# GNN layer: all of ScalarE's column copies behind the second eviction and the root

## The diff under test

The copies of an iteration stood in two halves: one behind the eviction of the attributes (and so ahead of the eviction of `h1`), one at the iteration's end behind the root. Now all of them stand at the iteration's end. Their number, their shapes and the registers they use are the same.

```diff
-                def columns(c):
+                def columns():
 
                     if cols is not None:
                         p0, p1, m, x, y = cols
-                        half = (p1 - p0) // 2
-                        for p in range(p0 + c * half, p0 + (c + 1) * half):
+                        for p in range(p0, p1):
                             act.activation(xcol[LISTS[y][1] * H:(LISTS[y][1] + 1) * H, x, p:p + 1],
                                            node_in[H:P, bass.ds(col_rows[p - p0], 1)], ACT.Copy)
...
-                columns(0)
                 if opens:
                     act.wait_ge(s_l1, i + 1)
                     act.activation(h1[:, 0:n], ps_l1[:, 0:n], ACT.Relu, bias=bias1[:, 1:2]).then_inc(s_h1, 1)
...
                 if early and early[1] == 6:
                     act.wait_ge(s_evar, early[0] + 1)
                     root_step(P, 0, TILES).then_inc(s_eroot, 1)
-                columns(1)
+                columns()
```

## The computation

```python
h = jnp.maximum(_layernorm(x, axis=-1), 0.0)
# in the layer, with h as its x, and row, col = src, dst:
msg = jnp.concatenate([h[row], edge_attr], axis=1)
msg = _mlp(msg, ...)       # relu(@w0+b0), relu(@w1+b1), relu(@w2+b2), layernorm, @wo+bo
agg = jax.ops.segment_sum(msg, col, num_segments=12500)
z = jnp.concatenate([h, agg, u[batch]], axis=1)
out = x + (h + _mlp(z, ...))
```

## Baseline

| | before |
|---|---|
| time, median of 3 | 1953.16 us |
| profiled execution's own time | 1955.89 us |
| its span | 1954.0 us |
| PE busy | 1460.4 us (75%) |
| DVE busy | 1411.7 us (72%) |
| ACT busy | 1125.6 us (58%) |
| POOL (GpSimd) busy | 1439.5 us (74%) |
| column copies on ACT, L636 | 3840, 384.6 us |
| mean granted TensorE clock | 0.937 |

### One profiled run, no edit

How to read it: one execution, slowest core, us unless ns; L and a number is a source line. 1 busy time by engine, 2 the same in 40 slices (tenths; PEclk the granted TensorE clock), 3 DMA queues, 4 the chain that set the end, 5 groups by cost and what they waited for, 6 DMA issues and landing times.

```text
span 1954.0 us, 49280 instructions
## 1 busy us (share of the span) xinstructions
PE 1460.4 (75%) x7536; PEld 824.0 (42%) x7536; DVE 1411.7 (72%) x8182; ACT 1125.6 (58%) x5197; POOL 1439.5 (74%) x1524
## 2 busy tenths in 40 slices
PE   2478888578777778777778778778777877777775
PEld 1245555334444344434444444444444444444443
DVE  7467777478777677877776777777776777777774
ACT  5235555257666657657656656656656656665651
POOL 7777777777777777777777777777777777777760
PEclk9789999789999999999989899999999999998987
DMA  6622222722222222222222222222222222222210
GB/s 187 141 48 59 59 59 53 44 55 61 56 56 59 57 55 56 60 61 60 55 61 55 55 66 55 55 62 59 55 60 55 56 61 61 55 66 54 62 40 13
DMA packets 179593, 119.59 MB, mean 61 GB/s; under 512 B 42462, under 2 KB 153431, under 8 KB 179255
## 3 DMA queue, kind: packets, MB, share of 16 engines
q0 software_dynamic: 48128, 49.33, 13.4%
q1 hardware_dynamic: 130983, 66.55, 13.1%
q10 hardware_dynamic: 144, 0.63, 0.1%
HBM read 106.56 MB, written 6.40 MB: 58 GB/s over the span
## 4 chain that ended last, share of the span: by engine, by line
POOL 44%; issue 20%; SPq 14%; PE 11%; ACT 4%; DVE 3%; DMA 2%; POOLq 0%; DVEq 0%; ACTq 0%
POOL hrow L559 44%; SPq L451 9%; SPq L447 2%; PE agg L1221 2%; PE l L1203 2%; PE l L1157 2%; PE l L1213 1%; ACT node_in L679 1%; DMA arow<-in_edge_attr_dram 1%; ACT h L684 1%; PE agg L1230 1%; SPq L436 1%; ACT h L643 1%; SPq L381 1%; PE tb L1147 1%
## 5 line engine op out<-in xcount | busy, mean ns | idle before, releaser
L559 POOL DMA_INDIRECT hrow<-h_tab,src_tab x1444 | 1373.7, 951 | 440.3 <-issue 439.4
L636 ACT ACTIVATE xcol<-node_in 64x1 f32 x3840 | 384.6, 185 | 7.5
L936 DVE TENSOR_SCALAR onehot<-iota,dst_tab,rstd 128x64 f32<-128x64 f32 x1564 | 373.3, 335 | 0.8 <-issue 0.7
L670 ACT ACTIVATE h<-l,w 128x512 f32<-128x512 f32 x196 | 134.4, 686 | 408.7 <-PE l L1213 366.8
L1157 PE MATMUL l<-h,w 128*128 128x512 f32 x392 | 223.1, 651 | 160.3 <-ACT h L684 160.3
L1188 PE MATMUL ta<-ident,hrow 128*128 128x128 f32 x742 | 131.8, 303 | 162.6 <-DMA hrow<-h_tab,src_tab 125.6
L1221 PE MATMUL agg<-onehot,cen 128*64 128x64 f32 x3128 | 228.3, 227 | 9.1 <-DVE onehot L936 9.0
L906 DVE COPY xcol<-node_in 64x1 f32 x1280 | 166.6, 149 | 92.2 <-issue 90.6
L914 DVE RECIPROCAL st<-st 128x8 f32<-128x8 f32 (+1 forms) x198 | 40.3, 204 | 266.9 <-ACT st L340 262.0
L1203 PE MATMUL l<-xT,w 128*128 128x512 f32 x392 | 232.1, 678 | 0.0
L1237 PE MATMUL l<-h,w 128*128 128x512 f32 x392 | 224.2, 654 | 0.0
(11 more groups left out here) (188 smaller groups left out, 1725.3 us busy)
## 6 DMA issues: line engine op xcount, KB each, us to landing
arow<-in_edge_attr_dram SPq DMA_DIRECT2D x195, 256.0 KB
own<-h_tab SPq DMA_DIRECT2D x2560, 0.2 KB
hrow<-h_tab,src_tab POOLq DMA_INDIRECT x1444
node_in<-zeros SPq DMA_DIRECT2D x1, 3328.0 KB, 25.0
xn<-in_x_dram SPq DMA_DIRECT2D x3, 1024.0 KB, 11.5
h_tab<-hn SPq DMA_DIRECT2D x3, 1024.0 KB
out_dram<-natf SPq DMA_DIRECT2D x10, 256.0 KB, 2.3
nat<-in_src_dram SPq DMA_DIRECT2D x1, 768.0 KB
```

Source lines behind the costliest of these rows:

```text
L559: pool.indirect_dma_start(out=to, out_offset=None, in_=table, in_offset=bass.IndirectOffsetOnAxis(ap=indices(j)[0:n, :], axis=0)).then_inc ...
L636: act.activation(xcol[LISTS[y][1] * H:(LISTS[y][1] + 1) * H, x, p:p + 1], node_in[H:P, bass.ds(col_rows[p - p0], 1)], ACT.Copy)
L936: last = nc.vector.tensor_scalar(onehot[:, j, q, :], iota[:, :], dst_tab[:, bass.ds(i * CPG - CPG + q // 2, 1), q % 2:q % 2 + 1], rstd[:, ...
```

## A guess before measuring

It took GpSimd's back-to-back gathers to bound about 64% of the span, with compute 8 groups behind near 630 us. About 27 us from slower iterations, plus perhaps a few from dense node steps, gave 1980 us, range 1954 to 2012 us.

## Timing with the edit

The edit hardly moved the run time (+0.31%).

| | before | after |
|---|---|---|
| time, median of 10 runs each | 1953.13 us | 1960.09 us (1957.1 to 1961.45) |
| ratio | | 1.0031, 95% interval 1.0022 to 1.0040 |
| profiled execution's own time | 1955.89 us | 1959.85 us |
| its span | 1954.0 us | 1957.9 us |
| PE / DVE / ACT / POOL busy | 1460.4 / 1411.7 / 1125.6 / 1439.5 us | 1425.9 / 1418.8 / 1103.2 / 1439.3 us |

The times and ratios given for the experiments leave out slow executions, of which the first experiment has one (2313.86 us) and the second one (2697.95 us).

A forecast was written before the change was run, and what follows sets the result against it.

The forecast's parts named there:

- h1 and the root gain next to nothing: ScalarE ahead of h1: the first half of the copies lay in a gap, with 0.31 us of waiting for TensorE left.
- h2 starts 1.2 to 1.4 us later: ScalarE's h2 eviction: behind 12 or 14 more copies it starts 1.2 to 1.4 us later.
- An iteration grows to about 9.3 us, against 9.5 us of gathers: Unhindered compute iteration: grows from 8.1 to about 9.3 us, so the slack against GpSimd's 9.5 us a group nearly goes.
- base of 8.1 us: Compute iteration before the change: about 8.1 us, from making up 8 groups in some 385 us, 630 to 1016 us.
- The compute engines were then the full 8 groups behind: Near 630 us: compute was 8 groups behind GpSimd, held up by SyncE, and caught up later, near 1016 us.
- The term of 27 us: From group 56 on: 140 iterations at 9.3 us end at 1932 us, not near 1905 us, about 27 us more.
- The strongest way to the other side: Smaller lag at 630 us, gather waits hide the later h2, kernel stays at 1953 us; chance 0.18 for within 0.2%.

The follow-up runs named there:

- the first experiment: The changed kernel with the old order of the copies put back in iterations 35 to 66 alone; 1956.56 us, ratio 1.0014.
- the second one: The kernel before with the new order of the copies in iterations 179 to 193 alone; 1956.57 us, ratio 1.0013.

## Afterwards

### Why the prediction was right in its direction and wrong in its size

**The cause of the outcome.** The change moves 12 or 14 copies of some 0.1 us each out of a gap of ScalarE into the place ahead of the h2 eviction. TensorE's transposes of h2, and behind them the next group's first layer, start that much later: TensorE's wait for h2 (the output of the third layer, which ScalarE evicts) rose from 47.5 to 258.6 us. An iteration that is behind the gathers took 7.86 us with 24 copies and now takes 8.92 to 9.14 us. GpSimd needs about 9.54 us a group, so most of this is hidden. Two things are not. One is the last iterations with copies, the very last (193) above all, behind whose late h2 nothing is left to make it up (the new order in iterations 179 to 193 alone: 1956.6 us, ratio 1.0013). The other is lag, the time by which the h1 eviction of a group starts behind the end of the group's last gather: it is 41 us at iteration 35, the old order makes it up by group 83, and the new one has not made it up near the end (12.5 us against 7.5 us at group 179). With the old order put back in iterations 35 to 66 alone the ratio was 1.0014; with it put back in iterations 179 to 193 alone it was 0.9997. The loss of 1.0031 (interval 1.0022 to 1.0040) needs the new order at the end, and the lag adds to it only there; how much either part weighs is less sure, as the intervals of the first two of these runs reach up to 1.0022 and 1.0023. In the profiles the last h1 comes 3.8 us later: 1.2 us of that is lag at group 193 (11.0 against 9.8 us), and 2.7 us lie between the h1 of group 193 and the next (10.38 against 7.66 us), of which the late copies are 1.3 us and a stretch at TensorE's lower clock the rest. The other 3 us of the 7 us between the medians are not located: the profiled execution of before took 1955.89 us, 2.8 us over its median.

**"h1 and the root gain next to nothing" from the earlier place being empty: right.** ScalarE now waits 1.39 us for TensorE ahead of h1 where it waited 0.17 us. In total it waited 238.7 us there, against 55.7 us before.

**"h2 starts 1.2 to 1.4 us later": right.** From h1 to h2 it was 2.12 us and is 3.42 us with 24 copies.

**"An iteration grows to about 9.3 us, against 9.5 us of gathers": right in size.** From group 59 at 644.0 us to group 195 at 1911.9 us it is 9.32 us an iteration. That it came out so well is in part luck. Its base of 8.1 us was worked out from a lag of 8 groups that was not there; the trace's own unhindered iterations happen to lie near it (7.86 us with 24 copies). From group 39 to 67, where before was behind the gathers, it took 8.94 us on average (445.6 to 696.1 us), since TensorE waited 15.8 us for attributes that came late, in 15 waits, and 5.1 us for the rows of own tiles. TensorE near 626 us of before:

```profile
626.81 0.42 PEld L1147 LDWEIGHTS tb<-ident,arow 128*128 128x128 f32 x4 [1.75 <-DMA arow<-in_edge_attr_dram]
626.82 0.66 PE L1147 MATMUL tb<-ident,arow 128*128 128x128 f32 x4 [0.93 <-DMA arow<-in_edge_attr_dram]
```

After the change the iterations at the full clock take 8.92 to 9.14 us with 24 copies and mostly 9.29 to 9.57 us with 28, 9.12 us over all kinds. Of the 100 from 39 to 139, 14 took over 10.4 us, each with a stretch in which TensorE's clock was at the lower of its two levels (from 614.4 to 625.6 us the granted clock was 0.85, and the same 36 matmuls kept TensorE busy 8.17 us, against 6.50 us in the iteration before). These bring the mean to 9.40 us, and so take 0.28 us of the 0.42 us by which an iteration could gain on the gathers. The forecast had neither the late attributes nor the clock.

**"The compute engines were then the full 8 groups behind": wrong, the step that failed.** The gathers can be no more than 8 groups ahead, the number of slots. A wait of 0.3 us for TensorE in the list of the gathers was read as the slots running out near 630 us. It is as long as the 0.30 us that lie between any two gathers, and no wait at all. The lag at group 59, at 620.7 us, was 15.6 us, under two groups. What a lag of 8 groups looks like was seen in the changed kernel with 6 more late copies: 77 us, and waits of up to 4.5 us, 90.6 us in sum. From that false lag the forecast's sum had the changed kernel at group 56 at 630 us, and went on with 140 iterations of 9.3 us to 1932 us, 27 us more than before, and so to 1980 us. The changed kernel's h1 of group 56 started at 614.4 us, 15.6 us sooner, and from there to group 195 there are 139 iterations, not 140, which is another 9.3 us. Started from the measured group 59, the same pace of 9.3 us gives 644.0 + 136 x 9.3 = 1908.8 us for group 195, where before it was 1908.1 us. The term of 27 us was then 4 us in the profiled runs (1911.9 less 1908.1 us) and 7 us in the medians.

**"The strongest way to the other side is that the lag is smaller, compute still catches up, and the time stays": near.** The lag was smaller, and compute all but caught up. It lies as close as that: with 0.14 us an iteration less (before with 12 more late copies, 9.26 against 9.40 us) the lag was made up by group 171 and the kernel took 1954.8 us. Of the 0.14 us some 0.07 us are copies; the rest is that 11 iterations instead of 14 had a stretch at the lower clock.

The Trainium skill, Perfetto Trace Analysis, section Identifying the Most-Contended Engine, takes the occupancy of Vector, Scalar and GpSimd to find the most contended engine, and for TensorE not the busy share of the matmuls but MFU and the busy share of the weight loads. By these busy shares it is GpSimd both times: 74% before and after, with DVE at 72% and the weight loads at 42% and 41%. The trace of before agrees (POOL has 44% of the chain that ended last); that of after does not (none of it, with 1439.3 us busy as before), and there the measurement decides. The section Optimization Strategy of the same page says that the most contended engine can change over time; the traces agree: before the change compute was behind the gathers up to about group 83, and from then on its lag stayed at 7 to 10 us and TensorE waited for gathered rows (125.6 us in all).

### What to carry to other kernels

Where a queue lies between a producer and a consumer, ask two things of a change: how the consumer's pace stands to the producer's, and where lag comes from and where it is made up. A slower consumer costs nothing while it still takes less time for an item than the producer and lag is made up before the end; it costs what is left at the end, and past the edge the difference in every iteration. Work on an engine that is waiting belongs into its waiting gaps, and a listed wait that is no longer than the engine's ordinary gap is no wait: measure lag from the two engines' own start times.

### What the runs showed that was not expected

- The edge is steep: from 9.26 to 9.40 us an iteration (12 more late copies on the kernel before, and the changed kernel) the time went from 1954.8 to 1960.1 us, and at 10.33 us (the changed kernel with 6 more copies) to 2095.9 us, with gathers at 9.54 us.
- Six copies on the kernel before, some 90 us of ScalarE's time in sum (900 copies of 0.1 us), moved the time by 0.5 us, within its interval.
- With the new order up to iteration 178 and the old one behind it, a lag of 15.7 us at group 179 was gone four groups later (8.0 us at group 183), among the densest node steps.
- A lower mean clock is not what slowed the kernel: from 620 to 1900 us the granted clock was higher after the change (windows view, before and then after). But what a stretch at the lower level costs depends on what is left to make it up. Before, 20 of the 100 iterations from 39 to 139 held one, and the lag was at its floor all the same, as the ones between took 8.77 us; after, 14 of 100 with 9.12 us between them were enough to leave the lag at 23.8 us.

```profile
620.00:1900.00 1280.00, 993.17 (x5027) 555.43 (x5026) 947.88 (x5595) 801.07 (x4109) 966.00 (x1020) 0.94 0.25 58
```

```profile
620.00:1900.00 1280.00, 966.29 (x5108) 546.45 (x5107) 968.75 (x5680) 794.09 (x4182) 965.54 (x1021) 0.98 0.23 58
```
